# Reordering three places of a four-block network kernel: a pipeline fill, the values of an attention, the activations of a feed-forward part

**Profile.** How to read it: one execution, slowest core, us unless ns; L and a number is a source line. 1 busy time by engine, 2 the same in 40 slices (tenths; PEclk the granted TensorE clock), 3 DMA queues, 4 the chain that set the end, 5 groups by cost and what they waited for, 6 DMA issues and landing times.

```text
span 966.7 us, 21515 instructions
## 1 busy us (share of the span) xinstructions
PE 839.7 (87%) x8256; PEld 685.0 (71%) x8256; DVE 676.3 (70%) x1990; ACT 563.2 (58%) x1065; POOL 450.4 (47%) x774
## 2 busy tenths in 40 slices
PE   4788873779999999989977778998999999989996
PEld 4677762568888888867755556786877777767885
DVE  4898853766888888764369985867777776966622
ACT  3454441345676666754578747677585758563651
POOL 1786653332555455444458862535435352515101
PEclk9977765558999999988778769999999999999999
DMA  8300001100000000000000000000000000000000
GB/s 273 103 25 13 19 18 53 48 1 2 1 3 2 2 3 1 2 1 2 1 1 1 0 1 1 1 1 12 2 1 12 1 12 1 12 1 12 12 1 22
DMA packets 22149, 16.38 MB, mean 17 GB/s; under 512 B 2832, under 2 KB 20504, under 8 KB 21792
## 3 DMA queue, kind: packets, MB, share of 16 engines
q1 hardware_dynamic: 21040, 14.40, 4.9%
q10 hardware_dynamic: 1008, 0.63, 0.2%
HBM read 10.82 MB, written 4.19 MB: 16 GB/s over the span
## 4 chain that ended last, share of the span: by engine, by line
PE 58%; DVE 21%; ACT 8%; POOL 5%; issue 5%; DMA 1%; ACTq 0%; POOLq 0%; SPq 0%; DVEq 0%
PE ps L1665 11%; PE ps L1666 7%; PE ps L1667 7%; PE ps L1744 7%; PE ps L1678 6%; DVE wall L1324 3%; PE ps L2107 3%; PE ps L1737 3%; PE ps L1660 2%; PE ps L1684 2%; DVE vbd L1078 2%; PE ps L2020 1%; DVE a_ln_st L108 1%; DVE raw L1463 1%; PE ps L1768 1%
## 5 line engine op out<-in xcount | busy, mean ns | idle before, releaser
L1665 PE MATMUL ps<-h_h,wh_h 128*128 128x512 f32 x256 | 106.1, 414 | 5.3 <-ACT raw L933 3.9
L1666 PE MATMUL ps<-h_h,wh_l 128*128 128x512 f32 x256 | 100.6, 393 | 0.0
L1667 PE MATMUL ps<-h_l,wh_h 128*128 128x512 f32 x256 | 100.5, 393 | 0.0
L1744 PE MATMUL ps<-w_e,he 128*128 128x128 f32 x512 | 86.5, 308 | 3.7 <-ACT he L731 3.3
L731 ACT ACTIVATE he<-ps,pp 128x256 f32<-128x256 f32 x128 | 59.8, 472 | 45.1 <-PE ps L1667 39.5
L1744 PEld LDWEIGHTS ps<-w_e,he 128*128 128x128 f32 x512 | 76.4, 220 | 6.1 <-ACT he L731 5.4
L1678 PEld LDWEIGHTS ps<-mov,hbd 32*128 32x128 f32 x2048 | 77.4, 230 | 0.0
L1678 PE MATMUL ps<-mov,hbd 32*128 32x32 f32 (+1 forms) x2048 | 76.4, 306 | 0.0
L583 POOL TENSOR_TENSOR term<-term 128x224 f32<-128x224 f32 (+2 forms) x48 | 37.9, 790 | 81.5 <-DVE term L1355 79.0
L117 POOL TENSOR_TENSOR b_ln_ve<-b_ln_mv,eps 128x2 f32<-128x2 f32 x64 | 13.2, 206 | 106.2 <-DVE b_ln_mv L111 106.2
L1665 PEld LDWEIGHTS ps<-h_h,wh_h 128*128 128x128 f32 x256 | 48.5, 189 | 19.1 <-ACT raw L933 4.9
(11 more groups left out here) (300 smaller groups left out, 2545.7 us busy)
## 6 DMA issues: line engine op xcount, KB each, us to landing
x<-in_x SPq DMA_DIRECT2D x16, 128.0 KB
w_h<-in_w_h SPq DMA_DIRECT2D x2, 1024.0 KB, 7.3
x<-x SPq DMA_DIRECT2D x16, 128.0 KB, 1.8
xB<-x SPq DMA_DIRECT2D x32, 64.0 KB
out_x<-xB SPq DMA_DIRECT2D x32, 64.0 KB
w_m<-in_w_m SPq DMA_DIRECT2D x3, 256.0 KB, 3.7
xB<-in_w_e SPq DMA_DIRECT2D x1, 512.0 KB
w_e<-in_w_e SPq DMA_DIRECT2D x1, 512.0 KB
```

The source lines that it names most:

```text
L1665: pe.matmul(dst, a_h, b_h, start=start, stop=True, skip_group_check=True)
L1666: pe.matmul(dst, a_l, b_h, start=False, stop=True, skip_group_check=True)
L1667: return pe.matmul(dst, a_h, b_l, start=False, stop=True, skip_group_check=True)
L1744: last = pe.matmul(ps[:, ACC, P * c:P * c + P], he[e % 2][:, P * c:P * c + P], w_e2[:, e, :], start=False, stop=True, skip_group_check=True)
```

**Starting point.**

| what | value |
|---|---|
| time, median of 3 runs | 972.19 us (970.89 to 981.05) |
| profiled execution: time, and its span | 968.46 us, 966.7 us |
| mean granted TensorE clock | 0.873 |
| PE (TensorE matmul) busy | 839.7 us, 87% |
| DVE (VectorE) busy | 676.3 us, 70% |
| ACT (ScalarE) busy | 563.2 us, 58% |
| POOL (GpSimd) busy | 450.4 us, 47% |

**Computes.**

```python
# 1: windowed attention, 16 heads of 8, 16 tokens back, sigmoid in place of softmax
tau = sigmoid(einsum('bthd,bthwd->bthw', q, nb_k) / SCALE)
y = x + einsum('bthw,bthwd->bthd', tau, nb_v).reshape(B, T, D) @ wo.T    # then a layernorm
# 2: attention over the first axis (16 long), then a choice among 8 experts
h = layernorm(x + softmax(q k) v @ out_w.T + out_b)
assign = max(top_k(softmax(h @ router_w.T + router_b), 2))
out = layernorm(h + (gelu(h @ w1[e].T + b1[e]) @ w2[e].T + b2[e] for e = assign))
# 3: state space block
x_ssm, z = split(layernorm(x) @ W_in); x_ssm = silu(conv(x_ssm)); dt = softplus(x_ssm @ dt_w + dt_b)
h_t = h_(t-1) * exp(dt * A) + (dt * x_ssm) * B_t;  y = (C_t h_t + x_ssm * D) * silu(z) @ W_out + x
# 4: ternary feed-forward, 128 -> 512 -> 512 -> 512 -> 128
h = silu(x w1) * (x w2);  h = gelu(h h1);  h = gelu(h h2);  out = h w3
```

**Change tried.** In the first stage VectorE only transposes the values (`vT`), and ScalarE spreads them under the head mask with four masked copies; TensorE waits for the spread values before the messages and no longer before the scores. In the fill of the second stage the projection stands right behind the scores, the input's statistics, transposes and the router's parts are moved accordingly, and two banks change places. In the last stage ScalarE's GELUs of a middle block stand ahead of the SiLUs, and VectorE computes the decay products before the statistics of an entering block.

```diff
@@ ScalarE, step_a
                     act.activation(mov[o][:, :], ps[:, 4 * o, 0:NT], ACT.Copy).then_inc(S["a_qT"], 1)
+                    act.wait_ge(S["a_vT"], n + 2)
+                    spread = flat3(vbd[o][:, :, :]).rearrange("p (k h c) -> p k h c", h=4, c=HD)
+                    for h in range(4):
+                        last = act.activation(spread[:, :, h, :], vT[o][:, :].rearrange("p (k c) -> p k c", c=HD), ACT.Copy,
+                                              scale=vmask[:, HD * h:HD * h + 1])
+                    last.then_inc(S["a_vbd"], 1)
@@ ScalarE, late_filling
                 transposed(o, ACC, n + 6, S["b_t_ps"], S["b_xh"])
+                act.wait_ge(S["b_qk_ps"], n + 6)
+                act.activation(mov[o][:, :], ps[:, HE, NT:2 * NT], ACT.Identity, bias=vec("bk")).then_inc(S["b_kT"], 1)
+                four_heads(o, HE, S["b_hbd"], bqm)
+                if have(1):
+                    act.wait_ge(S["b_hott_ps"], n + 2)
+                    act.activation(hotT[o][:, :], ps[0:NE, LATE, 0:NT], ACT.Copy)
+                    act.activation(hotTb[o][:, :], ps[0:NE, LATE, 0:NT], ACT.Copy).then_inc(S["b_hotT"], 1)
                 act.wait_ge(S["b_ht_ps"], n + 3)
...
-                act.wait_ge(S["b_qk_ps"], n + 6)
-                act.activation(mov[o][:, :], ps[:, qkv(n) + 1, 0:NT], ACT.Identity, bias=vec("bk")).then_inc(S["b_kT"], 1)
-                four_heads(o, qkv(n), S["b_hbd"], bqm)
...
@@ ScalarE, step_c
-                if have(0):
+                if middle is None and have(0):
                     skip_path(n)
...
-                if have(2):
+                if have(2) and middle is None:
                     silus(n + 2)
                 if middle is not None:
                     hidden1(middle, 0)
                     hidden1(middle, 1)
+                    if have(0):
+                        chunk_weights(n)
+                    if have(0):
+                        skip_path(n)
+                    if have(2):
+                        silus(n + 2)
+                    hidden1(middle, 2)
                     if have(2):
                         normed(n + 2)
-                    if have(0):
-                        chunk_weights(n)
                     if have(-2):
                         output_norm(n - 2)
-                    hidden1(middle, 2)
                     hidden1(middle, 3)
@@ VectorE, first stage
-            def values(l, b, done):
-
-                chain.link(dve.transpose(vT[l][:, :], ps[:, b + 2, 0:NT]))
-                dve.tensor_tensor(flat3(vbd[l][:, :, :]).rearrange("p (k h c) -> p k h c", h=4, c=HD),
-                                  vT[l][:, :].rearrange("p (k c) -> p k c", c=HD).unsqueeze(2).to_broadcast([P, 4 * NBLK, 4, HD]),
-                                  vmask[:, :].rearrange("p (h c) -> p h c", c=HD).unsqueeze(1).to_broadcast([P, 4 * NBLK, 4, HD]),
-                                  ALU.mult).then_inc(done, 1)
+            def values(n, l, b):
+
+                if n >= 2:
+
+                    dve.wait_ge(S["a_vbd"], n - 1)
+                dve.transpose(vT[l][:, :], ps[:, b + 2, 0:NT]).then_inc(S["a_vT"], 1)
@@ VectorE, the order of the fill's steps (the helpers hold the instructions of before)
+            def filling(n, q, have):
+                l, o = q % 2, 1 - q % 2
+                if have(5):
+                    low_part(o, LATE, n + 6, S["b_xh"], S["b_xl"])
+                input_stats(l, n)
+                if have(3):
+                    weights_turned(o, n + 4)
...
+                input_normed(l, n)
+                if have(4):
+                    largest(l, n + 5)
+                if have(5):
+                    values_turned(o, qkv(n) + 2, n + 6)
+                if have(4):
+                    values_spread(l)
+                if have(3):
+                    context(o, LATE, n + 4)
@@ VectorE, late_filling
+                weights_turned(o, n + 4)
                 low_part(o, ACC, n + 6, S["b_xh"], S["b_xl"])
+                b_ln1.apply(dve, lambda b: t_zn[l][:, b, :], lambda b: t_y[l][:, b, :], l, n + 3).then_inc(S["b_zn"], 1)
...
+                input_stats(l, n)
+                largest(l, n + 5)
+                values_turned(o, ACC, n + 6)
+                context(o, HE + 1, n + 4)
+                dve.wait_ge(S["b_xb"], n + 5)
+                input_normed(l, n)
+                values_spread(l)
@@ VectorE, step_c
-                if entering is not None:
-                    tokens_in(entering)
                 if middle is not None:
                     from_states(n - 1)
                     raised(middle, 3)
...
                 if have(0):
                     decay_products(n)
+                if entering is not None:
+                    tokens_in(entering)
@@ TensorE, step_a
-                    pe.wait_ge(S["a_vbd"], n + 1)
+                    pe.wait_ge(S["a_vT"], n + 1)
...
                 if have(0):
+                    pe.wait_ge(S["a_vbd"], n + 1)
                     pe.wait_ge(S["a_tau"], n * 2 + 2)
@@ TensorE, late_filling
                 pe.wait_ge(S["b_msgT"], n + 3)
-                pe.wait_ge(S["b_hbd"], n + 5)
-                out_tokens(HE, msgT[l], wf[:, 3, :], S["b_y_ps"])
+                pe.wait_ge(S["b_kT"], n + 5)
+                out_tokens(HE + 1, msgT[l], wf[:, 3, :], S["b_y_ps"])
+                pe.wait_ge(S["b_vT"], n + 5)
+                turn(ACC, t_xn[o], 2, S["b_xn"], n + 6, S["b_t_ps"])
                 scores(n + 4, l)
-                turn(ACC, t_xn[o], 2, S["b_xn"], n + 6, S["b_t_ps"])
+                pe.wait_ge(S["b_xl"], n + 6)
+                for k, (b, at) in enumerate(((HE, 0), (HE, NT), (ACC, 0))):
+                    last = product(ps[:, b, at:at + NT], wf_h[:, k, :], wf_l[:, k, :], xh[o][:, :], xl[o][:, :], True)
+                    if k > 0:
+                        last.then_inc(S["b_qk_ps" if k == 1 else "b_v_ps"], 1)
...
                 messages(n + 3, o, HE + 1)
```

More of the change, by code:

```diff
@@ L194, in build @@
         outer, layer0 = ctx, ExitStack()
-        fill_done, cast_ready, expA_ready, negA_ready, zero_ready = (sem(n) for n in (
-            "fill_done", "cast_ready", "expA_ready", "negA_ready", "zero_ready"))
+        fill_done, cast_ready, expA_ready, zero_ready = (sem(n) for n in (
+            "fill_done", "cast_ready", "expA_ready", "zero_ready"))
         w_loaded = {k: sem("w_loaded_" + k) for k in "abcd"}
@@ L335, in build @@
         W_ALL["a"] += 16 * 2
-        SEMS = """a_xn a_t_ps a_xh a_xl b_xh b_xl a_qk_ps a_v_ps a_qT a_hbd a_vbd a_s_ps a_tau a_m_ps a_msgT a_y_ps
+        SEMS = """a_xn a_t_ps a_xh a_xl b_xh b_xl a_qk_ps a_v_ps a_qT a_hbd a_vT a_vbd a_s_ps a_tau a_m_ps a_msgT a_y_ps
             a_y a_zn a_z a_o a_x a_stored b_xn b_xb b_t_ps b_qk_ps b_v_ps b_kT b_hbd b_vT b_vbd b_s_ps b_sm b_ex
@@ L1117, in step_a @@
                     dve.wait_ge(S["a_v_ps"], n + 2)
-                    values(o, 4 * o, S["a_vbd"])
+                    values(n + 1, o, 4 * o)
                 if have(-1):
@@ L1134, in _, with largest @@
                 step_a(n, n % 2, within(n))
[L1137 to L1146, removed]
+            def largest(l, n):
+                dve.wait_ge(S["b_s_ps"], n)
                 sc = ps[:, 0:4, 0:NT].rearrange("p g (j s) -> p g j s", s=BLK)
@@ L1151, in late_filling, with weights_turned, values_turned @@
                                   m4.unsqueeze(3).to_broadcast([P, G, NBLK, BLK]), ALU.subtract).then_inc(S["b_sm"], 1)
+            def weights_turned(o, n):
+                dve.wait_ge(S["b_ex"], n)
+                dve.transpose(flat3(pT[o][:, :, :]), flat3(ex[o][:, :, :])).then_inc(S["b_pT"], 1)
+            def values_turned(o, b, n):
+                dve.wait_ge(S["b_v_ps"], n)
+                chain.link(dve.transpose(vT[o][:, :], ps[:, b, 0:NT]))
+                dve.sem_inc(S["b_vT"], 1)
@@ new lines, in values_spread, with context @@
+            def values_spread(l):
+                dve.tensor_tensor(vden[l][:, :, :, 0:BLK].rearrange("p j g (h c) -> p (j g) h c", c=HD),
+                                  vT[l][:, :].rearrange("p (k c) -> p k c", c=HD).unsqueeze(2)
+                                  .to_broadcast([P, 4 * NBLK, 4, HD]),
+                                  by_head.unsqueeze(1).to_broadcast([P, 4 * NBLK, 4, HD]),
+                                  ALU.mult).then_inc(S["b_vbd"], 1)
+            def context(o, b, n):
+                dve.wait_ge(S["b_m_ps"], n)
+                msg = msg_ps(b).rearrange("p k g c -> p (k g) c")
+                chain.link(dve.reciprocal(rden[o][:, :, :], msg[:, :, BLK:BLK + 4]))
+                dve.tensor_tensor(flat3(t_ctx[o][:, :, :]).rearrange("p (k h c) -> p k h c", h=4, c=HD),
+                                  msg[:, :, 0:BLK].rearrange("p k (h c) -> p k h c", c=HD),
+                                  rden[o][:, :, :].unsqueeze(3).to_broadcast([P, 2 * G, 4, HD]),
+                                  ALU.mult).then_inc(S["b_ctx"], 1)
```

(63 more changed lines are left out.)

**After the run.** The edit saved 2.9% of the run time.

| what | before | after |
|---|---|---|
| median of 6 runs | 972.92 us (969.28 to 981.05) | 943.10 us (937.70 to 948.03) |
| ratio, with 95% interval | | 0.9714 (0.9676 to 0.9751) |
| profiled execution: time, span | 968.46, 966.7 us | 941.17, 939.3 us |
| mean granted TensorE clock | 0.873 | 0.900 |

The account below looks back on a forecast made before the run. TensorE, busy 87% of the span, was taken as the bound, with gains in its bubbles and two places where another engine sets the pace. Terms of 5 + 5 + 11 = 21 us off 972; predicted 952 us, range 943 to 965.

Parts of the forecast that it names:

- both waits: Last stage, per pair: TensorE's 0.78 us for the GELU and 1.43 us for terms go; 13 us, 11 kept.
- The three terms: First stage 5 us, second stage's fill 5 us, last stage 11 us: sum 21 us off 972.
- 0.35 us per tile: First stage: gain taken for each of 15 tiles once VectorE's values multiply leaves the step, 5 us.
- VectorE's work, about 12 us, limits a step that took 14 to 15: Second stage's fill, projection right behind the scores: over two steps and the exit 5 us.
- The extra table load: Last stage, ScalarE: one more load per pair, 1.28 us, falls into ScalarE's slack.
- The way to the other side: Sigmoid behind values' copies, third GELU behind a table load, each 1.3 us or more late: near 985 us; slower 0.04.

**Why the prediction was right, and where a term was off.**

The forecast was 952 us (943 to 965) and faster; measured were 943.1 us against 972.9. The time lies only 0.1 us inside the range's lower end. The direction and the mechanisms of the first stage and of the fill held; in the last stage both waits went, but their price was wrong. The three terms were sized 5, 5 and 11 us and came out near 9, 10 and 3, so that the errors cancelled: the sum was 21 us, the traces have some 22, and the medians differ by 29.8. That the number held is in part luck.

**The main cause.** Two of the three places make nearly all of the gain. In the first stage the multiply that spreads the values left VectorE, which was never idle there (9.2 us); in the fill of the second stage the projection no longer stands last and VectorE's order follows it (10.2 us). With the first alone the kernel went from 965.6 to 953.6 us, with the second alone to 953.5 us (ratios 0.9901 and 0.9898).

**First stage: mechanism right, term too small (5 us for 9.2).** I said that VectorE is never idle, that four masked copies fit into ScalarE's 3.2 us of idle time, and that a loop of about 6.3 us through scores, sigmoid, messages and output product remains. All three are in the trace: the copies take 1.76 us and leave 1.0 us idle, the step is 6.37 us against 6.98. The failing number was 0.35 us per tile, about half of the difference at the high clock level, taken for the steps in which the clock is low and TensorE alone takes about 8 us. A step at the high level gained 0.62 us, and at the low level no gain is seen (8.25 to 8.75 us with the multiply on VectorE, 8.30 and 8.50 us without). Yet the stage's end moved by 9.2 us in the means of eight traces, 0.61 us per step. The clock was higher there as well: 0.90 to 0.95 between 90 and 125 us in the three with the new order, 0.76 to 0.80 in four of the five others. So the price per step was too small, and a part of the 9.2 us can be the clock's; three traces against five don't show how much, or whether the new order raised it. With the multiply left on VectorE and only TensorE's wait moved, the time was 965.3 us against 965.35, and the step again 6.98 us: the work on VectorE, not the wait's place, was the cost.

**Fill: mechanism right, term too small (5 us for 10.2).** The failing step was "VectorE's work, about 12 us, limits a step that took 14 to 15". A late step takes 9.8 us from scores to scores, with VectorE busy for 9.0 of them, so VectorE does set the pace, but its work is less than 12 us. Before, the chain of waits ran from the router through the projection and the head copies (194.5 to 198.4 us in the trace) to the output product and only then to the next scores. I had also counted nothing for the steps ahead of the late ones, where the input's statistics and tokens moved ahead of the reductions in VectorE's order; they gave 2.6 us. The fill took 58.3 us in each of five traces of the old order and 47.7 to 49.1 us in three of the new one. The clock's part in it is small: where it was granted at 0.54 and 0.59 in the last two steps, they took 21.2 us, against 20.9 at 0.65 and 0.83 and 28.5 at 0.50 before. No run separates the projection's place from VectorE's order.

**Last stage: the waits went as forecast, the time didn't (11 us for 2.8).** The step that failed is "both waits should go: 2.2 us times 6 pairs". Both are gone from the inner pairs, 0.78 us for the GELU and 1.43 us for the terms, but the multiplication and the addition were both wrong. The trace before has the first wait in five pairs and the second, at 1.41 to 1.43 us, in three only, which is 8.2 us in all and not 13. And I added up the two as if each were a cost of its own, though TensorE goes on from both to results of one chain: statistics on VectorE, the block's sum and its scale on GpSimd, and the normalised tokens and the gated output on VectorE. GpSimd's scale came 33.7 us after the pair's start before and 33.6 us after the change. VectorE had reached it late before, at 34.5 us, so about 0.8 us could be won before the scale held it: now VectorE waits 2.46 us for the scale, and TensorE 1.75 us for the gated output. Inner pairs gained 0.8 to 1.0 us, not 2.2.

The 2.8 us can be taken apart by the two moves made alone. The earlier decays bring 0.8 us in each of the three inner pairs, to which the earlier GELUs add next to nothing (53.6 and 53.5 us). The earlier GELUs bring 1.0 to 1.3 us each in the first and the last of the five. The decays cost 2.5 us in the last, which in the changed kernel takes 52.4 us in place of 51.2. Neither alone changed the whole time beyond noise. With the GELUs alone (963.7 us against 965.6) the wait for terms grew by 0.73 us and the clock fell behind it, so that inner pairs became 1.0 us or more longer; with the decays alone it was 965.5 against 965.35. Moving GpSimd's scale ahead of four small instructions in the changed kernel took 1.1 to 1.5 us more off each inner pair, which shows the chain. In the whole time it doesn't show: that kernel took 0.9738 of the kernel before beside it, the changed one 0.9714.

**The extra table load: right.** A load takes 1.28 us, there are 13 in front of the middle blocks' GELUs where there were 8, and the third GELU starts 16.6 us after the pair's first wait (16.7 before). The Trainium skill, "ScalarE: Activation LUTs", section "What ACT_TABLE_LOAD costs", states 1283 ns for the load and about 1380 ns more for a drain. The load agrees, 1283 ns on average in the profile, and the drain doesn't show here, as the activation begins within 0.02 us of the load's end and the one before ends within 0.1 us of its start. The measurement decides.

**The way to the other side** (sigmoids and the third GELU late by 1.3 us) didn't happen.

**What stays open.** The stages' gains add up to 22 us (9.2, 10.2, 2.8) and the ratio says 28 us. In the two profiled executions the rest is 2.1 us of the first stage, 1.4 us ahead of the pairs and the slow pair's 1.6 us. It may be the clock, of which the kernel before got 0.873 in the profiled run and the changed one 0.884 to 0.904, or scatter between occasions: the kernel before had medians of 972.9, 965.6 and 965.35 us on three of them. No run here separates the two.

**What to carry to other kernels.**

Before you price a wait of the busiest engine, count in how many turns of the loop it stands, and look for the next chain that the engine will meet once the wait is gone. What can be won in a turn is bounded by when that chain's last instruction ends, counted from a fixed point of the loop.

Where an engine is never idle inside a loop, work moved off it pays until the next loop of waits binds: here 0.62 us of a multiply of about 1.6 us, with the receiver's idle time large enough to hold it. Moving only the wait paid nothing. A pipeline's fill is worth a look of its own: the few steps of one gave as much here as the fifteen steps of the stage ahead of it.

Look at the loop's last turn by itself: an order that fits the steady turns can cost as much in the turn without successors as it wins in three others (2.5 us here).

**What the runs showed that I had not expected.**

- A wait of TensorE can cost more than its length. After waits of 2.16 to 2.17 us the granted clock fell in three of three cases, for 3.4 us in two of them, adding 1.5 us, and for 6.7 us in the third. After waits of 1.35 to 1.43 us in the inner pairs it fell in two of twelve (four traces with the last stage as before). In the changed kernel it fell after the last pair's wait of 1.36 us and after none of its three waits of 1.6 to 1.75 us. So the length of the wait alone doesn't decide it.
- The granted clock of the profile reads 1.00 in the first steps of the launch, though the products run at the low level. Busy time and clock of the changed kernel's first full step:

```profile
16.05:25.51 9.46, 8.95 (x149) 8.20 (x150) 1.89 (x8) 7.48 (x17) 0.89 (x2) 1.00 0.94 355
```

The scores in it, in the timeline of TensorE; in the third to fifth steps they take 1.88 to 1.92 us in the same view:

```profile
16.32 3.49 PE L1730 MATMUL ps<-mov,hbd 32*128 32x48 f32 x64
```

- VectorE's seven decay products took 2.28 us while GpSimd ran instructions of at most 4 columns, 3.21 us in an inner pair of the kernel before, where GpSimd's 128x512 addition ran beside them, and 3.64 to 3.79 us with the decays alone moved, where GpSimd's 128x256 and 128x512 operations ran beside them. So the order on one engine went with a change in the length of another's work, by up to 1.5 us here.
